# Filter matrices in SBUF: contraction rows ordered filter by filter in place of term by term

### Which function is being tuned?

```python
U_plus, U_minus = _stu_conv(phi, u, PADDED_SL)          # causal FFT convolution with K = 16 filters
s = sigma ** SIGMA_POW
out = jnp.einsum('btkd,k,kde->bte', U_plus, s, Mpp)
out = out + jnp.einsum('btkd,k,kde->bte', U_minus, s, Mpm)
for i in range(Mu.shape[0]):                            # three taps
    ui = jnp.pad(u, ((0, 0), (i, 0), (0, 0)))[:, :sl]
    out = out + jnp.einsum('btd,de->bte', ui, Mu[i])
```

### Which lines change?

The 118 contraction rows are put in another order. Before, row 16 * i + k held filter k of term i, so that one load of `Mbf` wrote 16 neighbouring partitions. After, row 7 * k + i holds it, and one load writes partitions i, i + 7, ..., i + 105. The list of terms is put in another order as well, the same seven terms. The stores of spectra write rows of DRAM seven apart instead of 16 consecutive ones; each row is 3136 bytes, as before. The six rows of taps stay at 112 to 117. The number and size of the transfers, their order in the queue and all matmuls stay the same.

```diff
-TERMS = [(0, 0), (0, 1), (1, 0), (0, 2), (1, 1), (2, 0), (1, 2)]
-KT = 16 * len(TERMS) + 6
+TERMS = [(0, 0), (0, 1), (0, 2), (1, 0), (1, 1), (1, 2), (2, 0)]
+KF = 16 * len(TERMS)
+KT = KF + 6
...
-                    q.dma_start(self.D["VbD"][par, :, 112:118], self.D["c_ar"][par]).then_inc(S["d_ar"], 16)
+                    q.dma_start(self.D["VbD"][par, :, KF:KT], self.D["c_ar"][par]).then_inc(S["d_ar"], 16)
...
-                    e.dma_start(D["VbD"][q % 2, q // 2, 16 * i:16 * i + 16].rearrange("k c x -> k (c x)"),
+                    e.dma_start(D["VbD"][q % 2, q // 2, i:KF:len(TERMS)].rearrange("k c x -> k (c x)"),
                                 self.vp[t][16 * q:16 * q + 16, :]).then_inc(S["d_vb"], 16)
...
-        e.dma_start(M[16 * k:16 * k + 16, par, cs], D["Mbf"][par, TERMS[k][0]][:, cs]).then_inc(S[f"d_m{n}"], 16)
+        e.dma_start(M[k:KF:len(TERMS), par, cs], D["Mbf"][par, TERMS[k][0]][:, cs]).then_inc(S[f"d_m{n}"], 16)
     if part == 1:
-        for r, tap in ((112, par), (115, 2)):
+        for r, tap in ((KF, par), (KF + 3, 2)):
```

### Where does the old version spend its time?

The page is one execution under the profiler, slowest core; times in us unless marked ns, Lnnn a source line. Parts: engine busy times, 40 slices in busy tenths (PEclk is TensorE's granted clock), DMA queues, the critical chain, the costliest instruction groups (busy, mean ns, idle before and its releaser), DMA issues.

```text
span 1861.2 us, 76300 instructions
## 1 busy us (share of the span) xinstructions
PE 1766.9 (95%) x32475; PEld 1389.6 (75%) x32475; DVE 1286.2 (69%) x3723; ACT 1178.1 (63%) x2555; POOL 623.4 (33%) x799
## 2 busy tenths in 40 slices
PE   5899999999999988989999999999999999999998
PEld 3567676666767656766788888888888888876665
DVE  2677778888877765373577777777777777647665
ACT  5788888888867654323677777777777777630000
POOL 6555555565545442030532213333312233100000
PEclk8999999999999989999999999999999999999999
DMA  4422333433232313598322122212221222277782
GB/s 118 114 79 74 103 85 92 111 90 100 71 105 77 96 52 115 140 224 197 119 60 62 38 67 68 67 47 68 57 58 43 68 67 64 79 184 205 208 207 70
DMA packets 266000, 183.74 MB, mean 99 GB/s; under 512 B 39888, under 2 KB 263022, under 8 KB 263868
## 3 DMA queue, kind: packets, MB, share of 16 engines
q1 hardware_dynamic: 262782, 177.29, 36.5%
q0 software_dynamic: 640, 1.16, 0.2%
q10 hardware_dynamic: 2240, 0.40, 0.1%
HBM read 108.26 MB, written 70.63 MB: 96 GB/s over the span
## 4 chain that ended last, share of the span: by engine, by line
PE 69%; DVE 10%; DMA 6%; issue 4%; POOL 4%; SPq 4%; ACT 3%; DVEq 0%; POOLq 0%; ACTq 0%
PE banks L1368 20%; PE banks L1346 10%; PE banks L1349 9%; PE banks L405 6%; DVE zone L606 3%; PE banks L1185 3%; PE banks L399 3%; SPq L1484 3%; PE banks L364 2%; PE banks L1180 2%; PE banks L354 2%; DMA zone<-Yd 2%; PE banks L412 2%; DMA YL<-Yd 2%; PE banks L1556 2%
## 5 line engine op out<-in xcount | busy, mean ns | idle before, releaser
L1401 DVE COPY Gm<-banks 128x448 f32<-128x448 f32 x896 | 552.8, 639 | 215.4 <-PE banks L1346 135.6
L1387 ACT ACTIVATE Gm<-banks 128x448 f32<-128x448 f32 x896 | 515.8, 629 | 189.9 <-PE banks L1346 144.3
L1368 PE MATMUL banks<-Gm,U 128*32 128x128 f32 x12544 | 515.0, 274 | 8.7 <-issue 7.9
L1368 PEld LDWEIGHTS banks<-Gm,U 128*32 128x32 f32 x12544 | 338.9, 110 | 51.6 <-issue 50.2
L1349 PE MATMUL banks<-V,zone 118*32 118x224 bf16 x7040 | 292.6, 259 | 0.2 <-issue 0.2
L1425 POOL COPY U<-UL 128x896 f32<-128x896 f32 (+2 forms) x28 | 50.1, 1788 | 545.9 <-PE banks L1368 441.0
L1346 PE MATMUL banks<-V,zone 118*128 118x224 bf16 x1824 | 215.0, 260 | 0.8 <-ACT qT L1196 0.6
L868 POOL TENSOR_TENSOR W<-W,mx 128x280 f32<-128x280 f32 x196 | 130.2, 664 | 226.2 <-DVE mx L655 224.9
L1349 PEld LDWEIGHTS banks<-V,zone 118*32 118x32 bf16 x7040 | 193.7, 96 | 0.8 <-issue 0.6
L1346 PEld LDWEIGHTS banks<-V,zone 118*128 118x128 bf16 x1824 | 157.0, 98 | 47.4 <-issue 39.3
L1556 PE MATMUL banks<-YC,zone 98*98 98x256 f32 x768 | 173.8, 387 | 3.8 <-DVE YC L1628 3.8
(11 more groups left out here) (164 smaller groups left out, 2545.6 us busy)
## 6 DMA issues: line engine op xcount, KB each, us to landing
Yd<-YS SPq DMA_DIRECT2D x112, 224.0 KB, 4.3
W<-Vd SPq DMA_DIRECT2D x392, 49.0 KB
zone<-Yd SPq DMA_DIRECT2D x32, 392.0 KB
YL<-Yd SPq DMA_DIRECT2D x32, 392.0 KB
UL<-Ud SPq DMA_DIRECT2D x27, 448.0 KB, 4.1
zone<-Mbf SPq DMA_DIRECT2D x28, 256.0 KB
Vd<-W SPq DMA_DIRECT2D x56, 112.0 KB
T<-XR SPq DMA_DIRECT2D x28, 224.0 KB, 2.6
```

The source lines that it names most:

```text
L1368: ins = e.matmul(p[32 * x:32 * x + 32, :], self.U7[(2 * P + ch) % 3][:, sl, 8 * (3 - q):8 * (3 - q) + 32], self.Gm[:, par, r:r + 2, :], st ...
L1387: e.activation(dst, src, ACT.Copy).then_inc(S["gm_act"], 1)
L1401: v.tensor_copy(dst, src).then_inc(S["gm_dve"], 1)
```

### What were the times without the change?

| | |
|---|---|
| time, median of 3 runs | 1867.33 us (1863.99 to 1873.28) |
| the profiled execution: its span (its own time isn't given beside it; the three timed runs are the measure) | 1861.2 us |
| TensorE busy (PE) | 1766.9 us, 95% of the span |
| chain that ended last, by engine | PE 69%, DVE 10%, DMA 6%, POOL 4% |
| loads of matrices, `zone<-Mbf` | 28 of 256 KB, the first issued at 780.3, the last at 871.1 us |
| those nearest to the stall shown below | four issued from 801.8 us, three from 816.8 us |
| stores of tokens, `Un<-zone` | 28 of 224 KB, median 2.6 us from issue to landing |
| the seven such stores issued from 808.6 to 842 us | 2.4 / 5.8 / 10.7 us (least, median, longest) |

### Did it help?

The kernel needs nearly the same time, 0.36% less.

The changed kernel takes 1860.25 us (median of 14 runs, 1855.78 to 1869.6) where the kernel before takes 1866.84 us (14 runs, 1863.99 to 1873.28). The ratio is 0.9964, with a 95% interval of 0.9952 to 0.9977: a gain of 4.3 to 9.0 us, clear of noise but small. The profiled execution took 1859.26 us and has a span of 1857.9 us.

The account below looks back on a forecast made before the run. TensorE was taken to set the pace from 780 to 898 us except in one gap; 4.5 us of idle time plus 1.7 of clock, 6 us, off 1867.3 gave 1861 us, range 1854 to 1869.

Parts of the forecast that it names:

- slow because of where they write: Matrix loads at 780 to 898 us: writing 16 neighbouring partitions holds them to some 148 GB/s; every seventh nears 370 GB/s.
- a group of seven loads: Matrix loads, 1.9 MB a group, at 780 to 898 us: from 12.8 us to between 5 and 8 us.
- Most of the faster loads: At 780 to 898 us, most of the loads' saving lies behind TensorE's work and is worth nothing.
- The stall: TensorE before and in L1185: 5.95 us idle, then 3.4 us more at clock 0.50; at most 9.4 us back.
- 4.5 + 1.7 = 6 us: Expected gain at TensorE's stall: most of the idle time, 4.5 us, plus 1.7 us for the clock.
- The 1.7 us for the clock: L1185's 32 matmuls after the stall: the 3.4 us lost to low clock come back about as likely as not.
- VectorE waits for two stores of tokens, 10.69 and 6.54 us: At TensorE's stall: VectorE waits for two token stores, where the median store takes 2.6 us.
- the loads around the stores delay them: At the stall: token stores take 10.69 and 6.54 us, median 2.6, because matrix loads are queued around them.

### Why was the prediction right?

The main cause: matrix loads that write 16 neighbouring partitions ran at some 150 GB/s, and those that write partitions seven apart at about twice that (291 GB/s). Stores of tokens among these loads then landed earlier, VectorE waited 5.5 us less for them, and TensorE, which waits for VectorE near 830 us, lost its one stall and the low clock behind it. The stage in which TensorE computes the spectra of the tokens shrank from 121.16 to 113.39 us in the traces, and the time from 1866.84 to 1860.25. With this placement alone, and all else as before, the kernel took 1860.4 us; with it alone undone 1866.28 (the kernel before took 1865.26 beside these two).

- **The loads were taken to be slow because of where they write.** The prediction read this from the rate that fell from some 370 to some 148 GB/s once mostly matrix loads were left, and took it as an assumption. The run with only the placement changed and the run with only the placement undone bear it out, and rows two apart gave a rate and a stage in between, 188 GB/s and 118.15 us. It was forecast that a group of seven loads goes from 12.8 to between 5 and 8 us. No row times a group alone. With the store of token spectra issued just ahead of it, the last group was done about 12 us after its issue in place of 17.5, a saving of 5.5 us, and the time of the DMA engines over the whole execution shrank by some 6 us for each group (an estimate from 36.5 and 35.2% of the spans). Both fit the forecast's 4.8 to 7.8. The Trainium skill, page SBUF — State Buffer, section "Door 1: The DMA port swizzle", has four neighbouring partitions share one of 16 ports. By that map 16 neighbours lie on 4 ports, rows two apart on 8 (the seventh term still on 4), and rows seven apart on 14 or 15. The order of the three rates, some 150, 188 and 291 GB/s, and of the three stage lengths, 121.16, 118.15 and 113.39 us, agrees with it. No run here shows the ports themselves.
- **Most of the faster loads was said to be worth nothing.** That held. The last group was done at about 872 us in place of 884; half of that was its earlier issue (6.3 us), half the faster loads. TensorE was busy without a break from 862 to 888 us in both traces and got nothing from that.
- **The stall was sized at 5.95 us of idle time and 3.4 us of low clock, at most 9.4, and 4.5 + 1.7 = 6 us were expected back.** The sum met the measured 6.6 us (4.3 to 9.0), and the path was right, but both terms were too small, so that the sum came this close is partly luck. The trace shows 5.95 - 0.34 = 5.6 us of idle time back and the clock entirely, 13.95 - 10.8 = 3.2 us, less a new wait of 0.7 us for a reload of tokens. That makes 8.1 us; the stage is 7.8 shorter. The 1.7 us for the clock stood for half a chance; in the traces it either fell or didn't. With 5.95, 6.08 and 3.41 us of idle time the granted clock fell to 0.50 (1.2 GHz) behind it, with 1.20 and 0.34 us it stayed at 1.00 (2.4 GHz). The 7.8 us of the stage, from one trace each, lie inside the interval of the measured gain, so it isn't shown that anything gave part of them back.
- **The step that was misread: "VectorE waits for two stores of tokens, 10.69 and 6.54 us".** These rows of the chain run from a store's issue to its landing. VectorE had other work for most of that; its idle time before them was 3.66 and 3.24 us, and 8.0 in three waits. After the change the same two stores took 5.3 and 4.7 us. The first no longer kept VectorE waiting, the second did for 1.37 us, and all waits for these stores came to 2.5 us. The 5.5 us less are the 5.6 that TensorE gained, and the two went together in the other runs: VectorE's waits of 8.0, 5.5, 3.3 and 2.5 us came with idle times of TensorE of 5.95 us (before), 3.41 (rows two apart), 1.20 (only the placement changed) and 0.34 (after). The misreading did no harm to the sum, which started from TensorE's own idle time.
- **That the loads around the stores delay them** was shown by issuing the seven loads around them 90 to 103 us later, with neighbouring rows: the two stores took 5.2 and 2.5 us, the gap was gone and the stage took 113.33 us. The whole kernel took 1867.69 us all the same, beside 1865.26 for the kernel before. The slow loads now ran into the filter stage and were followed by another gap of 5.77 us. With the same loads seven rows apart the gaps there were 1.24 and 1.73 us, and the kernel took 1861.72 us beside 1868.08. So either speeding the loads up or moving them away takes the first stall away, but moving slow loads made another one.

### What carries over to other kernels?

When a transfer fills only a few partitions with long rows, look at GB/s where the DMA engines are full: a low rate there is a cost that everything else in the queues pays. The order of contraction rows is free as long as both operands share it, so spread the rows of each load over the partitions, and expect a gain only where some engine waits for a transfer in the end. In a chain of waits the length of a DMA piece is its flight, not the wait: take the idle time of the engine behind it.

### What did the runs show of the hardware?

- Where a load of 16 rows of 16 KB writes in SBUF set its rate with the DMA engines full: some 150 GB/s into neighbouring partitions, 188 with rows two apart, 291 with rows seven apart.
- A short stall cost more than itself. 5.95 us of idle time were followed by matmuls at half clock, and the 32 behind it took 3.2 us more than after the change; an idle time of 1.20 us before the same matmuls left the clock at 1.00.
- DMA engines that were full for some 10 us with slow matrix loads (165 to 193 GB/s) were followed by a gap of TensorE of 5.77 us for which the trace names no releaser. With faster loads (238 to 285 GB/s) the gaps were 1.24 and 1.73 us. The trace speaks for late instructions, though it wasn't tested: packets of 16 KB on the instruction queue, 3.7 to 4.5 us apart in the kernel before, were 12.1 us apart with the slow loads and 6.5 with the faster ones, and each of these gaps ended 2.8 us after one.
- Executions of almost the same program differ by several us outside the changed stage: 961.7 to 968.0 us for what follows it. A difference of two spans is no measure of a change of this size.
